# Decoder layer on one core: queries and keys projected in transposed form, self scores in plain fp32, cross mask made by GpSimd

### Which function is being tuned?

```python
# self attention (x: 32 x 256 x 256)
q = (x @ Wq).reshape(b, l, 16, 64).transpose(0, 2, 1, 3)
k = (x @ Wk).reshape(b, l, 4, 64).transpose(0, 2, 1, 3)
v = (x @ Wv).reshape(b, l, 4, 64).transpose(0, 2, 1, 3)
k = jnp.repeat(k, 4, axis=1); v = jnp.repeat(v, 4, axis=1)
q = q * cos + rotate_half(q) * sin            # rotate_half: (-second half, first half)
k = k * cos + rotate_half(k) * sin
attn = softmax(einsum('bhqd,bhkd->bhqk', q, k) / 8 + slopes * (key - query), axis=-1)
x = layernorm(x + einsum('bhqk,bhkd->bhqd', attn, v) @ Wo)
# cross attention: 16 heads of 16, windows of 64 queries against two windows of keys,
# layer norms ahead of all four projections, rotary
mask = (i >= j) & (j != -1) & (cell[query] == cell[key])
x = layernorm(x + xattn(x, ctx, ctx, cell))
# feed-forward, inner width 1024, ternary weights, 8-bit activations
x = layernorm(x + bitlinear(silu(bitlinear(x, w_gate)) * bitlinear(x, w_up), w_down))
```

### What does the change do?

Queries and keys are now projected in transposed form, in five units for a batch (proj 0 to 4; unit 1 is the keys): the weights are the stationary operand, 12 matmuls of 256 columns each. The steps K, Q, kT and qT are gone. ACT writes a scaled copy (flat), SP issues four DMAs of 64 KB that exchange groups of 32 partitions (swap), DVE multiplies the PSUM bank by the cosines (turn), POOL multiplies the exchanged copy by the sines and adds the two. The scores use these fp32 values in one plain fp32 product. The cross mask is made by POOL in four instructions. BODY, HEAD and TAIL have new step orders on all engines, and the memory set aside for DMA descriptors is set to 1024 bytes.

```diff
-    x_hi=1, x_lo=1, proj_mm=5, V_mm=1, rot_prod=6, rot_sum=5, q_raw=4, q_cos=4, v_ready=1, kT_mm=1, k_hi=1, k_ready=1, qT_mm=4, q_hi=4, q_ready=4,
+    x_hi=1, x_lo=1, proj_mm=5, V_mm=1, raw_ready=5, rot_cos=5, rot_sin=5, rot_sum=5, v_ready=1,
...
-BANKS = dict(K=3, V=3, Q=3, kT=4, qT=4, O=4, W=4, T=2, TX=3, G=5, U=6, NX=7, QX=7, QXT=7, KV=7, KXT=7, OX=7, BX=7,
+BANKS = dict(proj=3, V=3, O=4, W=4, T=2, TX=3, G=5, U=6, NX=7, QX=7, QXT=7, KV=7, KXT=7, OX=7, BX=7,
...
     "pe": [
-        (4, 'HT', 1), (1, 'S', 0), (1, 'qT', 1), (3, 'TX', 3, 0), (4, 'D', 1), (3, 'TX', 3, 1), (2, 'T', 15), (1, 'S', 1),
-        (3, 'OX', 1), (1, 'Q', 0, 2), (3, 'BX', 0), (2, 'O', 3), (1, 'T', 0), (3, 'BX', 1), (1, 'Q', 1, 2), (3, 'NO'),
-        (1, 'T', 1), (1, 'S', 2), (1, 'T', 2), (3, 'PO'), (2, 'W', 1), (2, 'KV', 0), (1, 'V'), (1, 'qT', 2), (1, 'T', 3),
-        (1, 'S', 3), (2, 'KV', 1), (1, 'O', 0), (1, 'T', 4), (2, 'NX'), (0, 'K'), (3, 'XQ'), (1, 'T', 5), (1, 'S', 4),
-        (3, 'G', 0), (3, 'U', 0), (2, 'QX'), (1, 'T', 6), (1, 'qT', 3), (3, 'G', 1), (3, 'U', 1), (0, 'Q', 0, 1),
-        (2, 'KXT'), (1, 'T', 7), (3, 'G', 2), (3, 'U', 2), (1, 'S', 5), (1, 'O', 1), (1, 'T', 8), (3, 'G', 3),
-        (3, 'U', 3), (2, 'QXT'), (0, 'Q', 1, 1), (1, 'T', 9), (1, 'S', 6), (2, 'SX', 0), (1, 'W', 0), (1, 'T', 10),
-        (2, 'TX', 0, 0), (2, 'SX', 1), (0, 'qT', 0), (2, 'TX', 0, 1), (1, 'T', 11), (1, 'S', 7), (2, 'SX', 2),
-        (1, 'O', 2), (2, 'TX', 1, 0), (1, 'T', 12), (3, 'HT', 0), (2, 'TX', 1, 1), (2, 'SX', 3), (2, 'OX', 0),
-        (2, 'TX', 2, 0), (1, 'T', 13), (0, 'kT'), (3, 'D', 0), (2, 'TX', 2, 1), (1, 'T', 14),
+        (1, 'T', 0), (1, 'proj', 4), (3, 'NO'), (1, 'T', 1), (1, 'S', 2), (1, 'T', 2), (3, 'PO'), (2, 'W', 1),
+        (2, 'KV', 0), (1, 'T', 3), (1, 'S', 3), (1, 'V'), (2, 'KV', 1), (1, 'O', 0), (2, 'NX'), (1, 'T', 4),
+        (0, 'proj', 0), (3, 'XQ'), (1, 'T', 5), (1, 'S', 4), (3, 'G', 0), (3, 'U', 0), (2, 'QX'), (1, 'T', 6),
+        (3, 'G', 1), (3, 'U', 1), (0, 'proj', 1), (1, 'T', 7), (2, 'KXT'), (3, 'G', 2), (1, 'S', 5), (3, 'U', 2),
+        (2, 'QXT'), (1, 'O', 1), (1, 'T', 8), (3, 'G', 3), (3, 'U', 3), (1, 'T', 9), (0, 'proj', 2), (1, 'S', 6),
+        (2, 'SX', 0), (1, 'W', 0), (2, 'SX', 1), (2, 'TX', 0, 0), (1, 'T', 10), (3, 'HT', 0), (2, 'TX', 0, 1),
+        (1, 'T', 11), (1, 'S', 7), (2, 'SX', 2), (2, 'TX', 1, 0), (1, 'O', 2), (2, 'TX', 1, 1), (1, 'T', 12),
+        (2, 'SX', 3), (2, 'OX', 0), (1, 'T', 13), (2, 'TX', 2, 0), (0, 'S', 0), (2, 'TX', 2, 1), (3, 'D', 0),
+        (3, 'HT', 1), (2, 'TX', 3, 0), (1, 'T', 14), (3, 'D', 1), (1, 'T', 15), (2, 'TX', 3, 1), (0, 'S', 1),
+        (2, 'OX', 1), (0, 'proj', 3), (2, 'BX', 0), (1, 'O', 3), (2, 'BX', 1),
...
     "pool": [
+        (4, 'HS', 0), (2, 'R', 10), (2, 'R', 11), (2, 'R', 12), (2, 'R', 13), (1, 'turn', 1), (1, 'turn', 2),
+        (2, 'R', 14), (4, 'HS', 1), (2, 'R', 15), (1, 'R', 0), (2, 'mask'), (1, 'R', 1), (4, 'ZS'), (2, 'C'),
+        (1, 'R', 2), (1, 'R', 3), (2, 'CS'), (3, 'OS'), (1, 'turn', 3), (3, 'FS'), (1, 'R', 4), (3, 'QN'), (0, 'X'),
+        (1, 'R', 5), (2, 'KV', 1), (1, 'R', 6), (2, 'YS'), (1, 'R', 7), (2, 'QX'), (1, 'turn', 4), (1, 'R', 8),
+        (1, 'R', 9), (0, 'turn', 0), (2, 'X1'),
+    ],
...
+                    elif kind == "swap":
+                        n, = args
+                        i = (UNITS * b + n) % 2
+                        sp.wait_ge(*at("raw_ready", b, n))
+                        sp.wait_ge(*at("rot_sum", b, n - 2))
+                        for r in range(4):
+                            sp.dma_start(swap[r * 32:(r + 1) * 32, i, :, :], flat[(r ^ 1) * 32:(r ^ 1) * 32 + 32, i, :, :])\
+                                .then_inc(swapped[i], 16)
                     elif kind == "load_xtok":
...
+                    elif kind == "proj":
+                        n, = args
                         pe.wait_ge(*at("x_lo", b))
                         pe.wait_ge(*freed(sem, bank, steps, place))
-                        for t in range(TT):
-                            last = project(0, t, psum[bank][:, t * 256:(t + 1) * 256], slice(0, 256))
+                        parts = ((x_hi, w_hi), (x_lo, w_hi), (x_hi, w_lo))
+                        for m in range(2):
+                            first = (m if n == 1 else 4 + 2 * GROUP[n] + m) * P
+                            for i in range(KT * 3):
+                                k, (xs, ws) = i // 3, parts[i % 3]
+                                last = mm(psum[bank][:, m * L:(m + 1) * L], ws[:, k, first:first + P], xs[:, k, :], start=i == 0, stop=i == KT * 3 - 1)
                         last.then_inc(sem["proj_mm"], 1)
...
-                    elif kind == "qT":
-                        u, = args
-                        pe.wait_ge(*at("rot_sum", b, 2 if u < 2 else 4))
-                        pe.wait_ge(*freed(sem, bank, steps, place))
...
+                            pe.wait_ge(*at("rot_sum", b, 1))
                         if m == 0:
-                            pe.wait_ge(*at("q_ready", b, u))
+                            pe.wait_ge(*at("rot_sum", b, u + 1 if u > 0 else 0))
                         pe.wait_ge(*at("s_neg", b, 4 * p - 1))
-                        parts = ((qq_hi, kk_hi), (qq_lo, kk_hi), (qq_hi, kk_lo))
                         for q in range(2):
-                            for i, (qs, ks) in enumerate(parts):
-                                for c in range(2):
-                                    half = slice(c * HD, (c + 1) * HD)
-                                    last = mm(psum[SCORES[c]][:, q * L:(q + 1) * L], qs[half, u % 2, m, q * P:(q + 1) * P],
-                                              ks[half, p // 4, :], start=i == 0, stop=i == 2)
+                            for c in range(2):
+                                half = slice(c * HD, (c + 1) * HD)
+                                last = mm(psum[SCORES[c]][:, q * L:(q + 1) * L], qq[half, u, m, q * P:(q + 1) * P],
+                                          kk[half, b % 2, p // 4, :], start=True, stop=True)
                         last.then_inc(sem["S_mm"], 1)
                     elif kind == "T":
                         n, = args
...
-                    elif kind == "K":
-                        four = bank[:].rearrange("p (t h n) -> p t h n", t=TT, h=KV)
-                        halves = bank[:].rearrange("p (t h a n) -> p t h a n", t=TT, h=KV, a=2)
...
-                                        rope[:, 1, :, :].rearrange("p t (o a n) -> p t o a n", o=1, a=2).to_broadcast([P, TT, KV, 2, HD // 2]),
-                                        ALU.mult).then_inc(sem["rot_prod"], 1)
-                    elif kind == "Q":
-                        t, c = args
-                        n = 2 * c + t - 1
-                        halves = bank[:].rearrange("p (h a n) -> p h a n", h=8, a=2)
...
-                        v.tensor_tensor(sines, halves[:, :, ::-1, :],
-                                        rope[:, 1, t, :].rearrange("p (o a n) -> p o a n", o=1, a=2).to_broadcast([P, 8, 2, HD // 2]),
-                                        ALU.mult).then_inc(sem["rot_prod"], 1)
-                    elif kind == "kT":
-                        dve.wait_ge(*at("k_hi", b))
-                        v.tensor_tensor(kk_lo[:], bank[:].rearrange("p (h n) -> p h n", h=2), kk_hi[:].bitcast(F32), ALU.subtract)\
...
-                    elif kind == "qT":
-                        u, = args
-                        dve.wait_ge(*at("q_hi", b, u))
-                        v.scalar_tensor_tensor(out=qq_lo[:, u % 2, :, :], in0=bank[:].rearrange("p (m n) -> p m n", m=2), scalar=q_scale[:, u:u + 1],
-                                               in1=qq_hi[:, u % 2, :, :].bitcast(F32), op0=ALU.mult, op1=ALU.subtract).then_inc(sem["q_ready"], 1)
+                    elif kind == "turn":
+                        n, = args
+                        i = (UNITS * b + n) % 2
+                        dve.wait_ge(*at("raw_ready", b, n))
+                        dve.wait_ge(*at("rot_sum", b, n - 2))
+                        v.scalar_tensor_tensor(out=turn[:, i, :, :], in0=psum[home(b, "proj", n)][:].rearrange("p (m n) -> p m n", m=2),
+                                               scalar=1.0 if n == 1 else 0.125 / FACTOR[GROUP[n]],
...
-                    elif kind == "mask":
-                        dve.wait_ge(*landed("cell_loaded", b))
-                        v.tensor_copy(cellqf[:], cellq[:]).then_inc(sem["cellq_ready"], 1)
-                        dve.wait_ge(*at("cellq_ready", b))
-                        for t in range(TT):
-                            v.scalar_tensor_tensor(out=mask[:, t, :], in0=cellk[:, t, :], scalar=cellqf[:, t:t + 1], in1=pen[:, t, :],
-                                                   op0=ALU.not_equal, op1=ALU.max).then_inc(sem["pen_ready"], 1)
-                        dve.wait_ge(*at("pen_ready", b, 1))
```

(154 more changed lines are left out.)

20 lines of the change are left out of this document (1 added, 19 removed), and 360 rows, old and new, of tables (BODY, HEAD, TAIL).

### What does the profiler show before the change?

The page is one execution under the profiler, slowest core; times in us unless marked ns, Lnnn a source line. Parts: engine busy times, 40 slices in busy tenths (PEclk is TensorE's granted clock), DMA queues, the critical chain, the costliest instruction groups (busy, mean ns, idle before and its releaser), DMA issues. The chain is left out here.

```text
span 2224.7 us, 58431 instructions
## 1 busy us (share of the span) xinstructions
PE 2139.7 (96%) x19659; PEld 1665.7 (75%) x19722; DVE 1906.7 (86%) x7884; ACT 1699.2 (76%) x4746; POOL 1420.7 (64%) x1670
## 2 busy tenths in 40 slices
PE   7899999999999999999999999999999999999986
PEld 6677777777777777777777777777777777777764
DVE  5778888888988889988888898888988888889876
ACT  4687778887778887777888777888777788877752
POOL 2566666666766666776666676666677666667531
PEclk9999999999999999999999999999999999999999
DMA  4010101101110110110110111011011111011100
GB/s 165 11 35 25 37 25 35 27 25 37 37 36 24 28 37 26 37 37 25 35 28 25 37 37 34 26 28 37 26 37 37 25 35 28 25 37 37 27 21 11
DMA packets 85399, 74.68 MB, mean 34 GB/s; under 512 B 18544, under 2 KB 79344, under 8 KB 85104
## 3 DMA queue, kind: packets, MB, share of 16 engines
q1 hardware_dynamic: 85104, 70.93, 11.8%
HBM read 45.72 MB, written 8.39 MB: 24 GB/s over the span
## 5 line engine op out<-in xcount | busy, mean ns | idle before, releaser
L1464 POOL TENSOR_TENSOR prob<-prob,precs 128x512 f32<-128x512 f32 x512 | 528.5, 1040 | 551.3 <-DVE precs L1053 548.0
L1372 ACT ACTIVATE prob<-prob,nmax 128x256 f32<-128x256 f32 x1024 | 508.6, 504 | 46.0 <-DVE nmax L1046 46.0
L1046 DVE CUSTOM_DVE_ANT_0 prob<-bank,alibi 128x256 f32<-128x256 f32 x1024 | 371.5, 419 | 23.3 <-PE bank L760 23.2
L1379 ACT COPY pT<-bank 128x512 f32<-128x512 f32 x512 | 302.8, 591 | 57.0 <-PE bank L644 55.8
L644 PE MATMUL bank<-ident,prob 128*128 128x128 f32 x2048 | 316.0, 277 | 3.5 <-ACT pT L1379 3.0
L1396 ACT ACTIVATE px<-px,nmx 128x128 f32<-128x128 f32 x1024 | 313.7, 398 | 6.2 <-DVE nmx L1158 6.2
L644 PEld LDWEIGHTS bank<-ident,prob 128*128 128x128 f32 x2048 | 231.1, 141 | 55.5 <-issue 39.2
L779 PE MATMUL bank<-pT,v_sb 128*64 128x256 f32 x2048 | 250.4, 387 | 4.0 <-DVE qq_lo L1037 3.6
L1158 DVE CUSTOM_DVE_ANT_0 px<-bank,mask 128x128 f32<-128x128 f32 x1024 | 226.4, 287 | 3.7 <-issue 1.7
L779 PEld LDWEIGHTS bank<-pT,v_sb 128*64 128x64 f32 x2048 | 137.2, 137 | 101.2 <-issue 39.9
L1460 POOL TENSOR_TENSOR qtok<-qtok,by_sin 128x512 f32<-128x512 f32 x128 | 164.7, 1287 | 56.0 <-DVE by_sin L1027 46.1
(11 more groups left out here) (223 smaller groups left out, 5950.0 us busy)
## 6 DMA issues: line engine op xcount, KB each, us to landing
raw<-in_xT SPq DMA_DIRECT2D x32, 256.0 KB, 3.0
xtok<-in_x SPq DMA_DIRECT2D x32, 256.0 KB, 2.9
kx_tok<-in_ctx SPq DMA_DIRECT2D x32, 256.0 KB, 3.0
raw<-in_ctxT SPq DMA_DIRECT2D x32, 256.0 KB, 3.0
kx<-k_sin SPq DMA_DIRECT2D x256, 32.0 KB, 2.0
vs<-vx SPq DMA_DIRECT2D x64, 128.0 KB, 2.3
out_y<-x SPq DMA_DIRECT2D x31, 256.0 KB, 3.2
cellk<-in_cell SPq DMA_DIRECT2D x32, 64.0 KB, 3.8
```

What stands on the lines that cost most here:

```text
L1046: v.tensor_tensor_reduce(out=prob[:, (2 * p + q) % SLOTS, c, :], in0=psum[SCORES[c]][:, q * L:(q + 1) * L], in1=alibi[:, p % 2, :], scale= ...
L1372: nc.scalar.activation(prob[:, (2 * p + q) % SLOTS, c, :], prob[:, (2 * p + q) % SLOTS, c, :], ACT.Exp, bias=nmax[:, i:i + 1], scale=-1.0, ...
L1379: nc.scalar.copy(pT[:, p % 2, :, :, q * P:(q + 1) * P].rearrange("p c k n -> p (c k) n"), bank[:].rearrange("p (c n) -> p c n", c=4)).then ...
L1464: g.tensor_tensor(prob[:, n % SLOTS, :, :], prob[:, n % SLOTS, :, :], precs[:, 2 * n:2 * n + 2].unsqueeze(2).to_broadcast([P, 2, L]), ALU. ...
```

### What were the times without the change?

| What | Value |
|---|---|
| time, median of 3 runs | 2224.98 us (2223.38 to 2226.06) |
| the profiled execution's own time | 2226.64 us |
| its span | 2224.7 us |
| PE busy | 2139.7 us, 96%, 19659 instructions |
| DVE busy | 1906.7 us, 86% |
| ACT busy | 1699.2 us, 76% |
| POOL busy | 1420.7 us, 64% |
| PE busy within 500 to 1000, 1000 to 1500 and 1500 to 2000 us | 493.38, 493.25 and 492.76 us |
| PE busy within 0 to 60 and 2140 to 2225 us | 46.09 of 60 and 59.00 of 85 us |
| DVE, lines 1015, 1017, 1027, 1032, 1037 (rotation and remainders) | 21.8 + 21.8 + 88.0 + 21.8 + 94.9 us |
| DVE, lines 1142, 1145, 1148 (cross mask) | 5.2 + 19.7 + 9.4 us |
| ACT, lines 1353, 1360, 1364 (copies of projections, rounded parts) | 75.4 + 19.4 + 88.6 us |
| POOL, lines 1451, 1457, 1460 (rotation) | 41.6 + 164.9 + 164.7 us |
| POOL, line 1464 (normalising), 512 instructions | 528.5 us |
| one DMA issue kx<-k_sin of 32 KB, issue to landing | 2.0 us |

### What was expected?

PE, busy for 96% of the span, was taken to bound the kernel: -0.95 us a batch, about -30 us, plus -5 us from shorter waits, gave 2190 us, between 2155 and 2225 us; faster by over 0.2% with chance 0.82.

### Faster or slower?

New time over old: 0.998, so close to no change.

| What | Before | After |
|---|---|---|
| median of 20 runs each, side by side | 2225.79 us (2223.11 to 2228.53) | 2221.07 us (2219.91 to 2223.49) |
| ratio, 95% interval | | 0.998 (0.9974 to 0.9987) |
| span of the profiled execution | 2224.7 us | 2219.2 us |

The change makes the kernel 4.7 us faster, where 35 us were forecast. First the page of the changed kernel: span, busy times, the chain that ended last, and the groups that the change touches.

What follows compares the result with a forecast made beforehand.

Steps and rivals of the forecast that it cites:

- Idle for under 8 us in 500, so what counts is PE's own work for a batch, times 32: Middle of the kernel: PE, 96% busy, sets the time; -0.95 us a batch, about -30 us in all.
- The sizes of PE's terms: PE's work in a batch: transposes -2.15 us, projections 0, scores +1.2 us, summing to -0.95 us.
- transposes of keys and queries: PE, each batch: five transposing steps of 0.43 us each leave, -2.15 us a batch.
- eight score steps: PE, each batch: a score step goes from 0.91 to 1.06 us in plain fp32, +1.2 us for eight.
- the projections: PE, each batch: columns kept, twelve matmuls of 256 columns took 1.45 us against 1.47 us, so 0.
- Start and end should hardly move: Kernel's start and end, outside the repeated batches: claimed to stay nearly as long as before.
- The relief of DVE and ACT: Less work on DVE (-170 us) and ACT (loses 183, gains about 110) only shortens PE's waits: -5 us in all.
- The named way to slower: Latency: units 1 and 2 on POOL, 5.2 us ahead of one normalisation; 2 us a batch, about 2255 us; slower 0.14.
- GpSimd's busy share: POOL over the whole kernel: loses 371 us, gains 412 and about 50, stays near 1510 us, under 70%.

### Why was the prediction wrong?

The changed kernel took 2221.07 us against 2225.79 us, ratio 0.998 (0.9974 to 0.9987). The main cause of so small a gain is that time taken off the matrix engine mostly came back as waits for ACT, DVE and GpSimd. Two runs measured it. With each self score as one rounded product (a step of 0.43 us instead of 1.06 us) 161 us of matrix work went and the changed kernel got 37.7 us faster; with three rounded products (0.91 us) 38 us went and it got 11.4 us faster. So 23 to 30% of a saving on the matrix engine paid, with the step orders of the changed kernel; the rate in the old orders was not measured. The change itself kept 0.26 of 1.30 us a batch, 20%.

- **"Idle for under 8 us in 500, so what counts is PE's own work for a batch, times 32"**: this is the step that failed. It gave 30 us for the middle of the kernel, and from batch 0's to batch 31's first product with the values 7.8 us were gained. Of the 1.30 us a batch that the changed steps and the output projection gave by start to start, 1.04 us turned up as longer spacing of unchanged steps, and a batch went from 65.75 to 65.49 us. The largest part, 0.82 us, is a transposing step of the feed-forward part that now stands right behind a product in the same PSUM bank and waits 0.75 us for DVE to empty it.
- **What the busy share had hidden**: first, waits. A matmul of 256 columns is recorded as 0.28 us long, but the next follows after 0.12 us, so a wait of up to 0.16 us between steps does not show as idle; in the kernel before, a transposing step of the probabilities took 0.78 us where it needs 0.43, with no idle time recorded. Second, that other engines were full in turn. In the kernel before DVE was busy for 19.8 of 20 us in one part of a batch (1044 to 1064 us) and ACT for 29.1 of 30 in another (993.34 to 1023.34 us). In the changed kernel GpSimd was busy for 9.8 of 10 us (1064.5 to 1074.5 us) and ACT for 10.0 of 10 (1079.5 to 1089.5 us). That PE's waits grew behind the shortened score steps is measured; that full engines cause them is argued, as no run made such an engine faster.
- **The busy share and the Trainium skill**: the Trainium skill, page "Perfetto Trace Analysis", section "Identifying the Most-Contended Engine", says that the matmul busy share is not a good measure of how close PE is to its limit; the traces here agree, with 96% busy and 23 to 30% returned. The reason given there is that pipelined matmuls look smaller in the trace; in these traces they look larger, 0.28 us against a pace of 0.12. The section "Optimization Strategy" of the same page of the Trainium skill says that the most contended engine can change over the kernel; here it changes within a batch.
- **Other causes that the traces exclude**: the clock was granted in full in the middle of both kernels, and DVE's score instructions took as long as before (420 against 419 ns, and 285 against 287 ns for the cross scores), so the added work on GpSimd did not slow them.
- **The sizes of PE's terms** were right within 0.5 us a batch. The transposes of keys and queries were put at 2.15 us a batch and were 2.59 with their waits; the eight score steps were put at +1.2 us and cost +0.92; the projections were put at 0 and were +0.07. Not foreseen: the two output projections went from 5.65 to 5.95 us a batch with unchanged code, their matmuls following each other after 120 instead of 114 ns in the second of them. No run tested why.
- **"Start and end should hardly move"** was wrong twice, and nearly cancelled. The start got 13.6 us longer (batch 0's first product with the values at 81.9 instead of 68.3 us). With only the start-up lists put back near to the old ones (fillers ahead of the wait for the weights and fewer between the first scores, exponentials ahead of the copy of V, weights loaded ahead of the tables) the kernel took 2210.24 us, 10.8 us less, and that product came at 72.7 us; what made the other 4.4 us is open. From the same product of batch 31 to the end it got 11.3 us shorter; in that part PE's idle time fell from 31.1 to 21.9 us. That this is the new order of the last lists is argued, not tested.
- **The relief of DVE and ACT, put at -5 us**: no run parts it from the rest. DVE lost 138 us and ACT 60 us of busy time, where 170 and 73 were forecast. A wait for DVE of 0.31 us a batch, ahead of the third cross score step, is gone, by the relief or by the new order, and the wait of 0.75 us for DVE is new. How much DVE and ACT have to do on average did not settle what PE waited for.
- **The named way to slower**, GpSimd's two rotation units back to back (they ran from 1016.83 to 1022.0 us ahead of a normalisation), did occur, and GpSimd's busy share was 69%, as forecast. PE's waits for GpSimd ahead of transposes of the probabilities cost 0.17 us a batch in the changed kernel, not 2 us; with the score steps at 0.43 us they cost 1.14 us.
- **That a visible wait is worth its length** was my own first theory for the rest, and fell. With the second transposes of the hidden layer, and the product behind them, moved two steps later the 0.75 us wait went, a 0.98 us wait for ACT's cross exponentials took its place, and the kernel took 2237.31 us, 16 us more. With the other wait (0.59 us a batch) removed by moving the first transposes of the cross queries one step, to their old place, 5.1 us came back of 19; in the kernel before the same wait had stood there, in gaps too small to show.

Open is which engine's chain holds most of a batch: after the largest relief of PE its waits were spread over ACT, DVE and GpSimd, 1.1 to 2.1 us each.

### What carries over to other kernels?

When PE is 96% busy but three other engines are at 64 to 86%, do not price a saving on PE at its length. Look at each engine in windows of a sixth to a third of a batch; where another one is at 95% or more, take the return as unknown, and not as full, until a run has measured it. And compare steps by start to start against the shortest time that the same step takes anywhere, since waits can hide between overlapping matmuls. A cheap run that makes one PE step shorter with all else the same gives the rate of return before the real change is built. And take start, middle and end apart by one landmark step: here +13.6, -7.8 and -11.3 us hid behind a difference of 5 us.
